# Ending of a graph network kernel: five exponentials, five logarithms and five tangents in a row on ScalarE

## What was changed

ScalarE's 15 functions of the ending keep their data, their semaphores and their buffers; only their order changes. Before, the order was exp 1-3, log 1-3, exp 4-5, tanh 1-3, log 4-5, tanh 4-5. After, it is exp 1-5, log 1-5, tanh 1-5. The other engines' programs stay as they are.

```diff
-            for n in range(0, 3):
+            for n in range(len(CHUNKS)):
                 exponential(n)
-            for n in range(0, 3):
+            for n in range(len(CHUNKS)):
                 softplus(n)
-            for n in range(3, 5):
-                exponential(n)
-            for n in range(0, 3):
-                tanh(n)
-            for n in range(3, 5):
-                softplus(n)
-            for n in range(3, 5):
+            for n in range(len(CHUNKS)):
                 tanh(n)
```

## The program it belongs to

```python
def mish(y):
    return y * jnp.tanh(jax.nn.softplus(y))

x_gcn = gcn_conv(x, edge_index, W_gcn, b_gcn)   # D^-1/2 A D^-1/2 (x W) + b
x_skip = x @ W_lin + b_lin
return mish(x_gcn + x_skip)                     # the caller adds this to x
```

## The kernel as it stood

| what | value |
| --- | --- |
| runs before | 2635.64 us median of 3, 2633.49 to 2636.86 |
| profiled execution | 2635.24 us, span of the trace 2633.4 us |
| busy over the span | PE 1488.8, VectorE 1609.6, ScalarE 649.5, GpSimd 1723.6 us |
| ending: last part added to last add's end | 2598.4 to 2629.0 us of the span |
| stretch 2596.90 to 2616.90 | VectorE 15.53 us busy, ScalarE 11.45, TensorE and GpSimd 0 |
| stretch 2616.90 to 2629.10 | VectorE 11.31 us busy, ScalarE 8.31, DMA 157 GB/s |
| stretch 2629.10 to 2633.40 | no engine busy, DMA 113 GB/s |

### One profiled run, no edit

The page is one execution under the profiler, slowest core; times in us unless marked ns, Lnnn a source line. Parts: engine busy times, 40 slices in busy tenths (PEclk is TensorE's granted clock), DMA queues, the critical chain, the costliest instruction groups (busy, mean ns, idle before and its releaser), DMA issues.

```text
span 2633.4 us, 40317 instructions
## 1 busy us (share of the span) xinstructions
PE 1488.8 (57%) x7686; PEld 1336.8 (51%) x7687; DVE 1609.6 (61%) x6603; ACT 649.5 (25%) x1952; POOL 1723.6 (65%) x1791
## 2 busy tenths in 40 slices
PE   0353587787788778778864544444444444444431
PEld 0232576776688678667864533333333333333331
DVE  9789677777777777777778443344434434333435
ACT  8742233333333333333322400000000000000003
POOL 0000677777777777777775377777777777777772
PEclk9865556656655665675566655555555555555555
DMA  1010222222222222222222111111111111111112
GB/s 54 15 45 29 66 76 76 76 76 76 76 76 76 76 77 77 76 76 76 77 76 58 53 39 40 39 40 39 40 39 39 39 39 39 39 40 39 40 39 52
DMA packets 93794, 146.17 MB, mean 56 GB/s; under 512 B 42656, under 2 KB 64672, under 8 KB 93760
## 3 DMA queue, kind: packets, MB, share of 16 engines
q0 software_dynamic: 70960, 131.23, 18.6%
q1 hardware_dynamic: 21808, 13.45, 1.7%
q10 hardware_dynamic: 992, 1.14, 0.1%
HBM read 134.65 MB, written 11.05 MB: 55 GB/s over the span
## 4 chain that ended last, share of the span: by engine, by line
POOL 31%; issue 28%; DMA 14%; DVE 12%; PE 9%; ACT 5%; DVEq 1%; POOLq 1%; SPq 0%; ACTq 0%
POOL got L430 31%; DMA got<-kv_table,idx_ring 7%; DMA got<-g_table,idx_ring 6%; PE psC L971 5%; DVE sums L1281 2%; ACT G L466 2%; PE psB L778 1%; DVE hot_b L1299 1%; DVE got L1060 1%; DVE low_hot L1304 1%; DVE T L1060 1%; DVE got L1061 1%; DVE T L1061 1%; ACT H L534 1%; ACT H L525 1%
## 5 line engine op out<-in xcount | busy, mean ns | idle before, releaser
L430 POOL DMA_INDIRECT got<-g_table,idx_ring x880 | 837.3, 951 | 324.5 <-issue 242.7
L430 POOL DMA_INDIRECT got<-kv_table,idx_ring x880 | 864.5, 982 | 268.2 <-issue 254.5
L971 PE MATMUL psC<-got,hot 128*128 128x96 f32 x1760 | 443.9, 434 | 635.8 <-DMA got<-g_table,idx_ring 624.4
L1281 DVE TENSOR_TENSOR sums<-sums,psC 128x100 f32 (+1 forms) x1760 | 442.2, 251 | 506.7 <-PE psC L971 410.8
L971 PEld LDWEIGHTS psC<-got,hot 128*128 128x128 f32 x1760 | 392.0, 328 | 694.3 <-issue 545.2
L887 PE MATMUL psC<-dst_i,hot 128*128 128x100 f32 x1760 | 396.4, 397 | 149.8 <-DVE dst_i L1352 149.7
L887 PEld LDWEIGHTS psC<-dst_i,hot 128*128 128x128 f32 x1760 | 346.4, 293 | 176.5 <-issue 166.4
L858 PE MATMUL psB<-Q,hotT 128*128 x1768 | 398.6, 401 | 27.3 <-DVE src_i L1316 26.4
L513 ACT COPY idx_ring<-partner 128x4 int32 (+1 forms) x448 | 86.0, 193 | 1246.0 <-DMA got<-g_table,idx_ring 1048.7
L858 PEld LDWEIGHTS psB<-Q,hotT 128*128 128x128 f32 x1768 | 372.0, 310 | 40.2 <-issue 40.2
L1316 DVE TENSOR_TENSOR src_i<-psB,got 128x384 f32<-128x384 f32 x220 | 122.6, 557 | 274.5 <-DMA got<-kv_table,idx_ring 269.0
(11 more groups left out here) (201 smaller groups left out, 1348.3 us busy)
## 6 DMA issues: line engine op xcount, KB each, us to landing
got<-kv_table,idx_ring POOLq DMA_INDIRECT x880
got<-g_table,idx_ring POOLq DMA_INDIRECT x880, 2.4
kv_table<-hot SPq DMA_DIRECT2D x10, 480.0 KB, 2.9
g_table<-G SPq DMA_DIRECT2D x10, 240.0 KB, 2.4
out_x<-T SPq DMA_DIRECT2D x4, 480.0 KB
list<-pair ACTq DMA_DIRECT2D x1, 832.0 KB, 4.6
list<-T SPq DMA_DIRECT2D x2, 208.0 KB
out_x<-T SPq DMA_DIRECT2D x1, 384.0 KB
```

The lines of the kernel that those rows point to most:

```text
L430: nc.gpsimd.indirect_dma_start(out=got[:, n, 0:width], out_offset=None, in_=table, in_offset=bass.IndirectOffsetOnAxis(ap=idx_ring[:, n:n ...
L971: mm = nc.tensor.matmul(psC[p][:, j * D:(j + 1) * D], hot[:, g, j, :], got[:, g * GRP + j, 0:D], start=True, stop=True)
L1281: nc.vector.tensor_tensor(at, at, psC[p][:, j * width:(j + 1) * width], ALU.add).then_inc(s_add[k], 1)
```

## Expected

Bounds: ScalarE's chain on VectorE's clipped inputs until the first tangent, then VectorE's multiplies and adds. A start 6.1 us later, less the 0.63 us wait, ends 5.4 to 5.5 us later: 2641.1 us, range 2638.4 to 2643.2.

## Measured

Run time stayed within half a per cent, up by 0.17%.

The change takes 2638.09 us (median of 20 runs, 2634.80 to 2642.94) against 2634.28 us (20 runs, 2628.04 to 2637.75), a ratio of 1.0017 with a 95% interval of 1.0011 to 1.0023. That is 3.8 us slower by the medians, and 2.9 to 6.1 us by the interval. The first three runs of the kernel before had a median of 2635.64 us, 1.4 us above the median of all 20.

What follows compares the result with a forecast made beforehand.

Steps and rivals of the forecast that it cites:

- the first tangent would be 6.1 us late: Ahead of VectorE's last pass: logarithms wait for the fifth clipped input, tangents for the fifth logarithm; start 2623.0 instead of 2616.91.
- two saved table loads would not make up for it: ScalarE's ending: the second exponential and second logarithm loads, 1.28 us each, go away but cannot make the kernel faster.
- the second exponential load: ScalarE's ending: a removed load of 1.28 us, claimed to lie where ScalarE would else wait for the fifth input.
- VectorE never waits again once its last pass has begun: VectorE's last pass: a tangent takes less than a multiply and an add, so the 0.63 us fourth-chunk wait goes away.

Runs made afterwards that it cites:

- batches of two and three: Against the kernel before, ScalarE does exp, log and tanh of chunks 1-2, then of chunks 3-5, with five table loads; 2633.38 us, ratio 0.9998.

## Afterwards

### Why the mechanism was right and the total came out 3 us lower

The measured outcome is 2638.09 us against 2634.28, a ratio of 1.0017 (1.0011 to 1.0023). Its main cause: with all exponentials ahead of all logarithms ahead of all tangents, VectorE's last pass of multiplies and adds gets its first tangent 6.1 us later, counted from the start of the ending (24.59 us after it instead of 18.50). It then saves only 0.7 us of a later stall, so the ending grows from 30.62 to 35.99 us, by 5.37. With the wait for tangents taken out of VectorE's last pass, the old and the new order had the same ending, 26.16 us.

Points 1 and 2 also rest on these lines of the kernel before, from the timeline of its ending (L709 is the exponential, L715 the logarithm, L721 the tangent):

```profile
2609.66 0.66 DVE L1492 TENSOR_SCALAR G<-T 128x960 f32<-128x960 f32 x1
...
2612.80 1.28 ACT L709 ACT_TABLE_LOAD   x1
2614.09 1.90 ACT L709 ACTIVATE H<-G 128x960 f32<-128x960 f32 x2
...
2618.69 1.28 ACT L715 ACT_TABLE_LOAD   x1
...
2622.08 1.28 ACT L721 ACT_TABLE_LOAD   x1
```

1. The forecast was that the first tangent would be 6.1 us late, and that held. Between the third and the fifth exponential ScalarE now stands idle for VectorE's clipped inputs: its waits for them grew from 9.2 to 13.1 us. From the end of the third exponential (2604.84 in the trace of the change) to that of the fifth (2610.76) it took 5.9 us, while before, behind the first three logarithms, when both inputs were there, the two took 1.9 us. That is 4.0 us. Five logarithms instead of three take 2.0 us more (5.04 against 3.07).

2. The forecast was that two saved table loads would not make up for it, and that held, though not for the whole of its reason. Ahead of the first tangent stand two loads in either order (the logarithm's, and one for the exponential or the tangent). The other two, ahead of the second logarithms and the second tangents, ran before beside VectorE's last pass, and all that they did to the end was part of one stall of 0.63 us. With two loads and a function of 0.20 us put back into the new order, between logarithms and so ahead of the first tangent, the ending was 2.91 us longer. So the new order with the old number of loads costs 8.28 us, and the smaller number brings that down to 5.37. What was wrong in the reason: the second exponential load was said to lie where ScalarE would else wait for the fifth input. The fourth clipped input was there at 2610.32, the load ran from 2612.80 to 2614.08, and the fifth input came at 2613.27, before a fourth exponential of 1.00 us begun at 2612.80 would have ended. So this load held up the first tangent by all of its 1.28 us (an estimate from these lines; no run takes it out alone). The new order gains nothing by its removal ahead of the first tangent, because the tangents' own load stands there instead.

3. Moving only the exponentials cost 4.11 us and moving only the tangents 4.10 us, 8.21 in sum, and both together cost 5.37. The difference is the two loads: either part alone still has five, and only both together have three. With two loads put back, the new order cost 8.28 us, 0.20 of it the function put in with them, so the parts add up closely while the number of loads stays the same.

4. The forecast was that VectorE never waits again once its last pass has begun; that held for the new order, where the pass took 11.40 us for five chunks. It is no general rule: with batches of two and three the pass began 3.7 us earlier than before, then stalled for 3.66 us ahead of its third chunk, and the ending gained only 0.70 us.

5. What was mis-sized is the total. It was forecast as 2641.1 us, 2638.4 to 2643.2, and as a little likelier to end above 0.2% slower than below; it came 3.0 us lower, 0.3 us under that range, and 0.17% above the kernel before. 1.4 us of that is the base: three runs of the kernel before had a median of 2635.64 us, twenty had 2634.28. The remaining 1.6 us is the difference between 5.4 us in the traces and 3.8 us in the medians. The stages ahead, whose instructions are the same, vary as much as the effect: in the eight traces the ending begins between 2594.86 and 2600.23 us. The runs allow 2.9 to 6.1 us, which holds 5.4. That the change gives 1.6 us back elsewhere was tried: with VectorE's last pass freed of its wait for tangents, the new order should then have been faster than the old by 1.6 us, and its median was 3.8 us slower. So a gain elsewhere is not borne out, and the spread of the stages ahead is the likeliest reason, though it is not shown; the runs don't fix the size better than their interval, nor whether it lies above or below 0.2%.

Fewer loads went here with a longer ending, three loads with 35.99 us against five with 30.62, since the ending is set by when another engine gets its first and its next input. The change follows a rule of the Trainium skill, "Batch activation calls by **set**, not by function" (ScalarE: Activation LUTs, section Table sets: the hidden batching unit). That exponential and tangent share a set, as this page of the Trainium skill says, the trace bears out: the three tangents of the kernel before followed its exponentials without a load. Here the loads that the grouping saved did not decide, but what the next engine waited for.

A switch of function with a load took 1.31 us in the trace of the change: the fifth exponential ended at 2610.76, the load ran from 2610.78 to 2612.06, and the first logarithm began at 2612.07. The same page of the Trainium skill (ScalarE: Activation LUTs, section What ACT_TABLE_LOAD costs) gives about 1283 ns for the load, which agrees, and about 1380 ns for a drain beside it, of which nothing shows here; by its 2.66 us, an estimate for the two loads put back would be 5.3 us, and with their function of 0.20 us they measured 2.91.

### What to carry to other kernels

Where one engine makes chunks, a second applies several functions and the first finishes them, fewer table loads pay only if the loads stand ahead of something that the finishing engine waits for: ask for each load which wait it lengthens. Count the time to the first result that the consumer needs, then check every later chunk for a stall; an engine kept waiting for its last inputs while it has earlier chunks to work on can lose more than the loads give back (here 4.0 us for the fourth and fifth input, against 2.91 us for two loads with a small function). A step of 5 us that is exact in the traces can come out, here, as anything from 3 to 6 us in runs that spread over 8 to 10, so compare the stretch that was changed before looking for a gain or loss elsewhere.

### What the runs showed that was not expected

Endings repeat to a few hundredths of a us while whole runs spread over 8 to 10 us: the two kernels without the wait have endings of 26.16 and 26.16 us, and the wait ahead of the fourth chunk was 0.63 us in the kernel before and 0.62 us with only the exponentials moved. In the eight traces the rest of the spread is there before the ending begins, since from the last add to the end of the span each takes about 4.4 us. The gathers on GpSimd of the second loop show a part of it: in the source view of their line the first and last of 880 gathers start at 1486.6 and 2591.0 us before, and at 1485.5 and 2587.2 us with the change, 1.1 us earlier at the start of the loop and 3.8 us at its end, with the same instructions.

```profile
L430 POOL DMA_INDIRECT got<-g_table,idx_ring x880: 941/947/2614, 1486.6 to 2591.0; - x176
```

```profile
L430 POOL DMA_INDIRECT got<-g_table,idx_ring x880: 940/944/2623, 1485.5 to 2587.2; - x176
```

The columns are the shortest, median and longest instruction in ns and the first and last start in us. From the first start to the last the loop takes 1104.4 us before and 1101.7 with the change; what makes the difference was not tried.
